# One fp32 copy of the turned tile in place of two fp32r parts, and a second split in the last stage

## The chip, the cores and the metric

The kernel runs on one core of a Trainium2 chip. The metric is the device time of one execution in microseconds, the median over the runs shown. Five engines work side by side and meet at semaphores: TensorE (PE in the rows, its weight loads PEld), VectorE (DVE), ScalarE (ACT), GpSimd (POOL) and SyncE (SP). SyncE computes nothing here; its queue issues nearly all DMAs, in the order of the program.

## The reference

The input x has 4 batches of 1024 tokens with 256 columns. It is normalised by its mean and variance to xn. Two branches read xn, and both are added to x:

```
xn  = (x - mean(x)) / sqrt(var(x) + 1e-5)
q, k, v = xn @ Wq, xn @ Wk, xn @ Wv            # 16 heads of 16 columns
attn = softmax(where(causal, q @ k.T, -inf) / 4)
a = (attn @ v) @ Wo + bo
w_gate, w_up, w_down = lut[gate_idx], lut[up_idx], lut[down_idx]   # table of 16 values
f = (silu(xn @ w_gate.T) * (xn @ w_up.T)) @ w_down.T               # 688 inner columns
out = x + a + f
```

## The kernel before, in words

All products are made in fp32r with an exactness of about twice that type: a value is kept as a high part (the value rounded to fp32r) and a low part (the rest), and a product is three matmuls, high by high, high by low and low by high (`products`, line 501). So everything that a matmul reads is split first: the high part is a copy with a change of type, the low part a subtraction of it from the value.

**Stage 1** goes over eight tiles of 512 tokens. For each, VectorE takes the statistics of x, GpSimd the root, VectorE normalises (`normalise`, line 857), TensorE turns the tile so that its columns lie on the partitions (`turn_tokens`, line 510, into two banks called `ps_xt`), ScalarE copies the high part `xth` out of PSUM (`high`, line 769) and VectorE subtracts it for the low part `xtl` (`low_half`, line 863). TensorE then projects the tile to q, k and v (`project`). Four q/k blocks are split again by ScalarE (line 746) and VectorE (line 868); v is copied out by ScalarE (line 760). The turning of tile n+1 stands in tile n, ahead of its fourth q/k block, and the load of x for tile n+2 is issued by ScalarE's queue early in tile n, once the parts of tile n-2 are stored (line 750).

SyncE stores what the later stages read (`store_tile`, lines 370 to 377), in this order for each tile: `xth` and `xtl` (512 KB each) into `xn_turned`, four q/k blocks of two parts (512 KB each), and v (512 KB). After the sixth tile's stores it loads q, k and v of the first head group (`load_group`, `load_values`, lines 389 and 393), then stores the last two tiles, and loads the second group.

**Stage 2** runs over 16 groups of four heads. Row maxima are found first: TensorE makes the scores for them (line 563), VectorE reduces them (line 920). TensorE makes the scores again, turned, with the maximum as two more rows (line 574); ScalarE takes the exponential (line 796); TensorE multiplies by v (line 653). The steps of neighbouring groups are interleaved in a fixed list, `STEPS`, so that the maxima run one group and more ahead. SyncE loads group g+2 while group g runs. Meanwhile GpSimd picks the feed-forward weights out of the table (lines 1034 and 1036, in `lut_tmp`), and at the end casts their high part `wf_hi` (line 1041). Near the start of the stage SyncE loads `xth3` and `xtl3` of tiles 0 and 1 back (`load_turned`, line 437).

**Stage 3** runs over the eight tiles again, with two sides of buffers. For each, TensorE makes six gate and up products from `xth3` and `xtl3` (`gate_up`, 66 matmuls, line 501), ScalarE takes silu, VectorE multiplies (line 938), and the hidden tile is split by ScalarE (line 827) and VectorE (`hidden_low`, line 945). TensorE then multiplies the hidden parts and the attention context by their weights (`project_out`). The context and 1/sum are loaded by SyncE (lines 462 to 469), multiplied by GpSimd (`cx`, line 1052) one tile ahead, and split by ScalarE (`cxh`) and VectorE (`cxl`, line 958). GpSimd also adds bo to x in four adds (line 1054). VectorE adds the output (line 966) and SyncE stores it. `divide_batch` takes the reciprocal of a batch's sums, on every second tile.

Of the kernel before, what the change touches and what calls it, by code (L numbers as in the profile page):

```python
# [29 lines left out]
P = 128  # L30
# [133 lines left out]
def build(nc, x, wq, wk, wv, wo, bo, lut, gate_idx_t, up_idx_t, down_idx_t, out):  # L164
    with ExitStack() as ctx:
# [19 lines left out]
        v_d = nc.dram_tensor("v_rows", [NG, TPB, P, BLK * DH * HG], F32, kind="Internal").ap()  # L185
        xt_d = nc.dram_tensor("xn_turned", [NT, 2, P, KC, TOK], F32, kind="Internal").ap()
        ctx_d = nc.dram_tensor("context", [B * H, 2 * DH, S], F32, kind="Internal").ap()
# [55 lines left out]
        xth = sided(one, "xth", [P, KC, TOK], F32R)  # L243
        xtl = sided(one, "xtl", [P, KC, TOK], F32R)
        parts = sided(one, "parts", [P, 4, 2, TOK], F32R)
        v_sb = sided(one, "v_sb", [P, GPB, BLK, DH, HG], F32)
# [7 lines left out]

        three = Region(ring.at)
        xth3 = sided(three, "xth3", [P, KC, TOK], F32R)
        xtl3 = sided(three, "xtl3", [P, KC, TOK], F32R)
# [38 lines left out]
        v_stored = [sem(f"v_stored{u}", 16) for u in range(2)]  # L296
        xt_stored = [sem(f"xt_stored{u}", 2 * 16) for u in range(2)]

# [11 lines left out]
        in3_landed = [sem(f"in3_landed{u}") for u in range(2)]  # L310
        xt3_landed = [sem(f"xt3_landed{u}") for u in range(2)]
        sums_landed, recip_done, per_sum_stored = sem("sums_landed"), sem("recip_done"), sem("per_sum_stored")
# [23 lines left out]
        def _(sp):  # L336
# [30 lines left out]
            def store_tile(t, u, n):  # L367
                sp.wait_ge(xtl_done, n + 1)
                for half, src in ((0, xth[u]), (1, xtl[u])):
                    sp.dma_start(xt_d[n, half], src[:].bitcast(F32)).then_inc(xt_stored[u], 16)  # L370
                for w in range(4):
                    sp.wait_ge(part_lo_done, after(part_lo_done, 4 * n + w + 1))
                    rows = qk_d[w // 2, :, bass.ds(t * D + (w % 2) * P, P), u * TOK:(u + 1) * TOK]
                    sp.dma_start(rows.rearrange("k p s -> p k s"), parts[u][:, w].bitcast(F32)).then_inc(qk_stored[u], 16)  # L374
                sp.wait_ge(v_out, after(v_out, n + 1))
                rows = v_d[bass.ds(t * GPB, GPB), u].rearrange("g p n -> p g n")
                sp.dma_start(rows, v_sb[u][:].rearrange("p g k d h -> p g (k d h)")).then_inc(v_stored[u], 16)
# [43 lines left out]
            for u in range(TPB):  # L421
                sp.wait_ge(qk_stored[u], after(qk_stored[u], B * 4 * 16))
                sp.wait_ge(v_stored[u], after(v_stored[u], B * 16))
                sp.wait_ge(xt_stored[u], after(xt_stored[u], B * 2 * 16))

# [8 lines left out]

            def load_turned(u, n):
                for half, dst in ((0, xth3[u]), (1, xtl3[u])):
                    sp.dma_start(dst[:].bitcast(F32), xt_d[n, half]).then_inc(xt3_landed[u], 16)

# [8 lines left out]

            for u in range(TPB):
                load_turned(u, u)
            move_group(0, 0, 0, True)  # L450
            phase2_groups(move_group, 1, NG - 2)
            store_context(NG - 3)
            place_max((NG - 1) % RING3, NG - 1)
# [17 lines left out]
            def store_out(n, u):  # L471
                sp.wait_ge(out_done, after(out_done, BLK * (n + 1)))
                sp.dma_start(orows[n], out_sb[u][:]).then_inc(out_stored[u], 16)

            sp.wait_ge(cx_stored, after(cx_stored, NG * 16))
            sp.wait_ge(pv_done, after(pv_done, NV * NG))
# [3 lines left out]
            with sp.Fori(0, B - 1) as t:  # L480
                divide_batch(t + 1)
                for u in range(TPB):
                    store_out(t * TPB + u, u)
                    load_turned(u, t * TPB + u + TPB)
                    load_context(t + 1, u, t * TPB + u + TPB)
                    load_per_sum(t + 1, u)
# [7 lines left out]
        def _(pe):  # L494
# [11 lines left out]
            def turn_tokens(n, u):  # L506
                pe.wait_ge(xn_done, n + 1)
                for k in range(BLK):
                    for c in range(KC):
                        mm = nc.tensor.transpose(ps_xt[:, c, k * P:(k + 1) * P], xn[u][:, k, c * P:(c + 1) * P], ident[:])  # L510
                mm.then_inc(turned, 1)
# [184 lines left out]
            def gate_up(t, u, n):  # L696
                pe.wait_ge(xt3_landed[u], 2 * 16 * (t + 1))
                for m in range(HT):
                    pe.wait_ge(hid_done, after(hid_done, HT * n + m - 1))
                    tiles = (2 * m, 2 * m + 1) if m < MT else (2 * m,)  # L700
                    for o, tile in enumerate(tiles):
                        mm = products(ps_gu[m % 2][:, o], [(gu_hi[:, c, tile], gu_lo[:, c, tile], xth3[u][:, c], xtl3[u][:, c])
                                                           for c in range(KC)])
                    mm.then_inc(gu_done, 1)
# [31 lines left out]
        def _(act):  # L736
# [5 lines left out]
            def split_tile(t, u, n, more, more2):  # L742
                act.wait_ge(qk_stored[u], after(qk_stored[u], 4 * 16 * t))
                def part_hi(w):
                    act.wait_ge(qk_done, 4 * n + w + 1)
                    nc.scalar.copy(parts[u][:, w, 0], ps_qk[w]).then_inc(part_hi_done, 1)

                if more2:
                    act.wait_ge(xn_done, n + 1)
                    nc.scalar.dma_start(xin[u][:], xrows[n + 2]).then_inc(x_landed[u], 16)  # L750
                part_hi(0)
                part_hi(1)
                if more:
                    high(t, u, n + 1)
                part_hi(2)
                part_hi(3)
                act.wait_ge(v_done, after(v_done, n + 1))
                act.wait_ge(v_stored[u], after(v_stored[u], 16 * t))
                for g in range(GPB):
                    ins = nc.scalar.copy(v_sb[u][:, g].rearrange("p k d h -> p k h d"),  # L760
                                         ps_v[:, :, g * HG * DH:(g + 1) * HG * DH].rearrange("p k (h d) -> p k h d", d=DH))
                ins.then_inc(v_out, 1)

            def high(t, u, n1):

# [6 lines left out]
            nc.scalar.copy(xth[0][:], ps_xt).then_inc(xth_done, 1)  # L772
            with act.Fori(0, B - 1) as t:
                for u in range(TPB):
# [5 lines left out]
            for u in range(TPB):  # L780
                act.wait_ge(qk_stored[u], after(qk_stored[u], B * 4 * 16))
                act.wait_ge(v_stored[u], after(v_stored[u], B * 16))
                act.wait_ge(xt_stored[u], after(xt_stored[u], B * 2 * 16))

# [51 lines left out]
        def _(dve):  # L836
# [105 lines left out]
            def hidden_low(n, m):  # L942
                dve.wait_ge(hid_hi_done, HT * n + m + 1)
                rows = P if m < MT else 64
                nc.vector.tensor_tensor(hid_lo[0:rows, m], hid[m % 2][0:rows], hid_hi[0:rows, m], ALU.subtract).then_inc(hid_lo_done, 1)

            def divide_batch(t):
                dve.wait_ge(sums_landed, 16 * (t + 1))
                nc.vector.reciprocal(batch_sums[:], batch_sums[:]).then_inc(recip_done, 1)

            def finish(t, u, n, more):
                for m in range(HT):
# [3 lines left out]
                    if m == CONTEXT_AT:  # L956
                        dve.wait_ge(cxh_done, n + 1)
                        nc.vector.tensor_tensor(cxl[:], cx[u][:], cxh[:], ALU.subtract).then_inc(cxl_done, 1)
                hidden_low(n, HT - 1)
                if u == 0 and more:  # L960
                    divide_batch(t + 1)
                dve.wait_ge(xb_done, n + 1)
                dve.wait_ge(out_stored[u], after(out_stored[u], 16 * t))
                for b in range(BLK):
                    dve.wait_ge(y_done, after(y_done, BLK * n + b + 1))
                    nc.vector.tensor_tensor(out_sb[u][:, b], ps_y[b], x3[u][:, b], ALU.add).then_inc(out_done, 1)

            divide_batch(0)
            with dve.Fori(0, B - 1) as t:
# [7 lines left out]
        def _(pool):  # L977
# [59 lines left out]
            for u in range(TPB):  # L1037
                pool.wait_ge(qk_stored[u], after(qk_stored[u], B * 4 * 16))
                pool.wait_ge(v_stored[u], after(v_stored[u], B * 16))
                pool.wait_ge(xt_stored[u], after(xt_stored[u], B * 2 * 16))  # L1040
            nc.gpsimd.tensor_copy(wf_hi[:], wf[:]).then_inc(wf_hi_done, 1)


# [4 lines left out]
            pool.wait_ge(pad_done, 1)  # L1048
            with pool.Fori(0, B) as t:
                for u in range(TPB):  # L1050
                    pool.wait_ge(in3_landed[u], 5 * 16 * (t + 1))
                    nc.gpsimd.tensor_tensor(cx[u][:], cx[u][:], per_sum[u][:], ALU.mult).then_inc(cxn_done, 1)  # L1052
                    for b in range(BLK):
                        ins = nc.gpsimd.tensor_tensor(x3[u][:, b], x3[u][:, b], bo_b[:], ALU.add)
                    ins.then_inc(xb_done, 1)

# [25 lines left out]
```

## Time and profile before

| what | value |
|---|---|
| median of 3 runs | 814.81 us (811.91 to 817.04) |
| the profiled execution's own time | 813.19 us |
| its span | 811.4 us |
| busy: PE, DVE, ACT, POOL | 732.5, 526.4, 432.4, 483.8 us |
| DMA moved | 101.79 MB in 72014 packets |
| turned tile stored / loaded | 16 stores of 512 KB (median 8.2 and 8.8 us to landing), 16 loads of 512 KB (4.7 and 6.0 us) |

The profile is of one execution. Its busy times are means over three stages that have different limits, so what a change is worth has to be read in the stage where it acts. A timeline row gives start and duration in microseconds, the engine, the line of the kernel, the operation, what it writes and reads, and in brackets how long the engine had been idle and what ended that. SPq and ACTq are DMA issues.

### The profile page before, as it was taken

What the parts mean: (1) busy time and instruction counts of PE and PEld (TensorE: products, weight loads), DVE (VectorE), ACT (ScalarE), POOL (GpSimd) and SP (SyncE); (2) the same over time, 40 slices, a digit from 0 to 9 for tenths busy, and PEclk for the clock granted to TensorE, in tenths of its full rate; (3) what the DMA queues carried; (4) which work ended last, traced back from release to release, by engine and by line L of the source; (5) the groups of instructions that cost most, each with busy time, mean ns of one, the idle gap of its engine ahead of it and who ended that gap; (6) DMA issues with size and microseconds to landing.
All of it is one profiled execution on the core that took longest, in us unless ns stands there. A gap on an engine that the chain in (4) does not pass through costs nothing.

```text
span 811.4 us, 16393 instructions
## 1 busy us (share of the span) xinstructions
PE 732.5 (90%) x6240; PEld 482.8 (60%) x6240; DVE 526.4 (65%) x646; ACT 432.4 (53%) x790; POOL 483.8 (60%) x180
## 2 busy tenths in 40 slices
PE   3999868998998988899898899888899999999998
PEld 3877735444444444444444444443369988998897
DVE  5666487777787787777778778777025544455343
ACT  2444403776677667667667766767742332224322
POOL 3521999999999999999999991000005321333030
PEclk9999855999999999999999999999999999999999
DMA  8999997146247436525624633700034254324400
GB/s 255 342 390 399 326 294 186 38 94 118 43 80 118 61 61 118 82 59 99 113 44 85 119 57 66 118 28 2 34 123 145 77 158 158 95 76 146 155 26 26
DMA packets 72014, 101.79 MB, mean 125 GB/s; under 512 B 24544, under 2 KB 47376, under 8 KB 71952
## 3 DMA queue, kind: packets, MB, share of 16 engines
q1 hardware_dynamic: 68784, 97.80, 47.2%
q10 hardware_dynamic: 3168, 3.15, 1.2%
q8 instruction: 41, 0.67, 0.4%
q14 instruction: 21, 0.17, 0.1%
HBM read 58.09 MB, written 42.21 MB: 124 GB/s over the span
## 4 chain that ended last, share of the span: by engine, by line
PE 77%; ACT 7%; DVE 6%; DMA 5%; SPq 3%; issue 2%; POOL 0%; DVEq 0%; ACTq 0%; POOLq 0%
PE ps L501 31%; PE ps L653 18%; PE ps L563 15%; ACT ering L796 6%; PE ps L574 6%; PE ps L549 6%; DVE mx L920 5%; DMA xin<-in_L_attn_x 2%; SPq L389 1%; DMA context<-ctx_sb 1%; DMA kst<-qk_parts 1%; SPq L374 1%; DMA w_raw<-in_L_attn_Wo 1%; PE ps L510 1%; PE ps L639 0%
## 5 line engine op out<-in xcount | busy, mean ns | idle before, releaser
L920 DVE TENSOR_REDUCE mx<-ps 128x2 f32<-128x1024 f32 (+2 forms) x320 | 349.7, 1116 | 103.0 <-PE ps L549 58.7
L796 ACT ACTIVATE ering<-ps 128x512 f32<-128x512 f32 x576 | 307.9, 602 | 173.7 <-PE ps L549 139.2
L563 PE MATMUL ps<-kst,qst 48*128 48x512 f32 (+3 forms) x768 | 240.0, 424 | 53.7 <-ACT ering L796 30.0
L1034 POOL TENSOR_SCALAR lut_tmp<-idx,lut_b 128x1408 f32<-128x1408 int32 (+1 forms) x45 | 232.5, 5167 | 4.6
L563 PEld LDWEIGHTS ps<-kst,qst 48*128 48x128 f32 x768 | 115.5, 196 | 193.1 <-DVE mx L920 75.0
L574 PE MATMUL ps<-qst,kst 50*128 50x512 f32 (+3 forms) x768 | 226.4, 394 | 4.1 <-ACT ering L796 4.1
L653 PE MATMUL ps<-ering,vg 128*32 128x512 f32 (+3 forms) x1536 | 163.2, 513 | 0.0
L1036 POOL TENSOR_TENSOR wf<-wf,lut_tmp 128x1408 f32<-128x1408 f32 (+1 forms) x45 | 147.7, 3281 | 3.7
L574 PEld LDWEIGHTS ps<-qst,kst 50*128 50x128 f32 x768 | 114.7, 189 | 16.5 <-ACT ering L796 15.1
L1052 POOL TENSOR_TENSOR cx<-cx,per_sum 128x1024 f32<-128x1024 f32 x8 | 19.8, 2479 | 123.5 <-DMA per_sum<-one_over_sums 123.5
L938 DVE TENSOR_TENSOR hid<-ps,gated 128x512 f32<-128x512 f32 x40 | 27.7, 692 | 96.0 <-ACT gated L814 96.0
L814 ACT ACTIVATE gated<-ps 128x512 f32<-128x512 f32 (+1 forms) x48 | 28.6, 596 | 111.7 <-PE ps L501 111.7
L501 PE MATMUL ps<-xth,wf_lo 128*128 128x512 f32 x176 | 69.9, 397 | 0.0
L501 PE MATMUL ps<-xtl,wf_hi 128*128 128x512 f32 x176 | 69.7, 396 | 0.0
L501 PE MATMUL ps<-xth,wf_hi 128*128 128x512 f32 x176 | 68.6, 390 | 1.1 <-ACT ctx_sb L802 1.1
L1046 POOL MEMSET hid_hi<- 64x512 f32 x1 | 0.5, 524 | 105.5 <-PE ps L653 105.5
L653 PEld LDWEIGHTS ps<-ering,vg 128*32 128x32 f32 x1536 | 44.8, 145 | 29.4 <-issue 17.6
L549 PE MATMUL ps<-mask_qk,ident_b 64*128 64x128 bf16 (+2 forms) x768 | 61.5, 232 | 0.0
L501 PE MATMUL ps<-wf_lo,hid_hi 128*128 128x256 f32 x192 | 54.1, 282 | 0.0
L501 PE MATMUL ps<-wf_hi,hid_lo 128*128 128x256 f32 x192 | 53.8, 280 | 0.0
L501 PE MATMUL ps<-wf_hi,hid_hi 128*128 128x256 f32 x192 | 53.8, 280 | 0.0
L549 PE MATMUL ps<-mask_kq,ident_b 64*128 64x128 bf16 (+2 forms) x640 | 53.8, 234 | 0.0
(80 smaller groups left out, 925.3 us busy)
## 6 DMA issues: line engine op xcount, KB each, us to landing
qk_parts<-parts SPq DMA_DIRECT2D x32, 512.0 KB, 8.5
qst<-qk_parts SPq DMA_DIRECT2D x96, 128.0 KB, 4.5
kst<-qk_parts SPq DMA_DIRECT2D x96, 128.0 KB, 6.6
context<-ctx_sb SPq DMA_DIRECT2D x16, 512.0 KB, 6.3
xn_turned<-xth SPq DMA_DIRECT2D x8, 512.0 KB, 8.2
xn_turned<-xtl SPq DMA_DIRECT2D x8, 512.0 KB, 8.8
v_rows<-v_sb SPq DMA_DIRECT2D x8, 512.0 KB, 9.8
vg<-v_rows SPq DMA_DIRECT2D x32, 128.0 KB, 6.0
```

The costliest lines, as they stand in the source:

```text
L501: mm = nc.tensor.matmul(dst, left, right, start=start and i == 0, stop=stop and i == n - 1)
L549: return nc.tensor.matmul(dst[:, :, c0:c1], ident_b[rows, slot], moving, start=False, stop=bool(half), skip_group_check=True)
L563: return nc.tensor.matmul(ps_m[i % MBANKS][:, p, o * w:(o + 1) * w], qst[r][rows, heads[o] // PAIR, qb * P:(qb + 1) * P], kst[r][rows, hea ...
L574: return nc.tensor.matmul(score_bank(r, slot_of(u))[:, col:col + w], kst[r][rows, h // PAIR, j * P:(j + 1) * P], qst[r][rows, h // PAIR, q ...
L653: mm = nc.tensor.matmul(ps_cx[32 * h:32 * h + 2 * DH, q0 % 512:q0 % 512 + w], vg[r][:, j, :, h], e, start=v in (0, HALVES[0] + 1), stop=v ...
L796: nc.scalar.activation(ering[:, u % ERING], score_bank(r, slot_of(u)), ACT.Exp, scale=SCALE).then_inc(exp_done, 1)
L814: nc.scalar.activation(gated[m % 2][0:rows], ps_gu[m % 2][0:rows, 0], ACT.Silu).then_inc(gated_done, 1)
L920: nc.vector.tensor_reduce(dst, ps_m[i % MBANKS][:, :, 0:n * w].rearrange("p e (h k) -> p e h k", k=w), AX.X, ALU.max).then_inc(reduced, 1)
L938: nc.vector.tensor_tensor(hid[m % 2][:], ps_gu[m % 2][:, 1], gated[m % 2][:], ALU.mult).then_inc(hid_done, 1)
L1034: then(nc.gpsimd.tensor_scalar(dst, idx[:, c0:c1], float(v), lut_b[:, v:v + 1], ALU.is_equal, ALU.mult))
L1036: then(nc.gpsimd.tensor_tensor(wf[:, c0:c1], wf[:, c0:c1], picked, ALU.add))
L1052: nc.gpsimd.tensor_tensor(cx[u][:], cx[u][:], per_sum[u][:], ALU.mult).then_inc(cxn_done, 1)
```

## The change

In stage 1 ScalarE makes a second copy of the turned banks, `xt`, as plain fp32, after VectorE has taken the low half (`keep_turned`); it stands between the fourth q/k part and the v copies. SyncE stores that one tile of 512 KB in place of the two parts. TensorE's turning of a tile now also waits until the copy of the tile before is made, and the high copy no longer waits for the store of an earlier tile (the new copy does).

In stage 3 one buffer `xt3`, where `lut_tmp` was, takes the loaded tile. GpSimd copies its high part to `xth3` and VectorE subtracts it for `xtl3`; `gate_up` waits for the latter. The load of tile 0 is issued once `wf_hi` is cast, that of tile 1 after the last context store and ahead of the context loads, each later one once VectorE has split the tile before. GpSimd's loop over the batches is written out.

```diff
-        xt_d = nc.dram_tensor("xn_turned", [NT, 2, P, KC, TOK], F32, kind="Internal").ap()
+        xt_d = nc.dram_tensor("xn_turned", [NT, P, KC, TOK], F32, kind="Internal").ap()
...
+        xt3 = Region(start_of["lut_tmp"])("xt3", [P, KC, TOK], F32)
...
             def store_tile(t, u, n):
-                sp.wait_ge(xtl_done, n + 1)
-                for half, src in ((0, xth[u]), (1, xtl[u])):
-                    sp.dma_start(xt_d[n, half], src[:].bitcast(F32)).then_inc(xt_stored[u], 16)
+                sp.wait_ge(xt_out, n + 1)
+                sp.dma_start(xt_d[n], xt[u][:]).then_inc(xt_stored[u], 16)
...
-            def load_turned(u, n):
-                for half, dst in ((0, xth3[u]), (1, xtl3[u])):
-                    sp.dma_start(dst[:].bitcast(F32), xt_d[n, half]).then_inc(xt3_landed[u], 16)
+            def load_turned(n):
+                sp.wait_ge(xtl3_done, n)
+                sp.dma_start(xt3[:], xt_d[n]).then_inc(xt3_landed, 16)
...
-            for u in range(TPB):
-                load_turned(u, u)
             move_group(0, 0, 0, True)
             phase2_groups(move_group, 1, NG - 2)
+            sp.wait_ge(wf_hi_done, 1)
+            sp.dma_start(xt3[:], xt_d[0]).then_inc(xt3_landed, 16)
             store_context(NG - 3)
...
+            load_turned(1)
             sp.wait_ge(cx_stored, after(cx_stored, NG * 16))
...
                 for u in range(TPB):
+                    load_turned(t * TPB + u + TPB)
                     store_out(t * TPB + u, u)
-                    load_turned(u, t * TPB + u + TPB)
                     load_context(t + 1, u, t * TPB + u + TPB)
...
             def turn_tokens(n, u):
                 pe.wait_ge(xn_done, n + 1)
+                if not isinstance(n, int) or n > 0:
+                    pe.wait_ge(xt_out, n)
...
             def gate_up(t, u, n):
-                pe.wait_ge(xt3_landed[u], 2 * 16 * (t + 1))
+                pe.wait_ge(xtl3_done, n + 1)
...
                 part_hi(3)
+                if more:
+                    keep_turned(t, u, n + 1)
                 act.wait_ge(v_done, after(v_done, n + 1))
...
-                act.wait_ge(xt_stored[1 - u], after(xt_stored[1 - u], 2 * 16 * (t + u)))
                 nc.scalar.copy(xth[1 - u][:], ps_xt).then_inc(xth_done, 1)
+
+            def keep_turned(t, u, n1):
+
+                act.wait_ge(xt_stored[1 - u], after(xt_stored[1 - u], 16 * (t + u)))
+                act.wait_ge(xtl_done, n1 + 1)
+                nc.scalar.copy(xt[1 - u][:], ps_xt).then_inc(xt_out, 1)
...
+            def turned_low(u, n):
+                dve.wait_ge(xth3_done, n + 1)
+                nc.vector.tensor_tensor(xtl3[u][:], xt3[:], xth3[u][:], ALU.subtract).then_inc(xtl3_done, 1)
...
                 hidden_low(n, HT - 1)
+                if u == 0 or more:
+                    turned_low(1 - u, n + 1)
                 if u == 0 and more:
                     divide_batch(t + 1)
...
+            def turned_high(u, n):
+                pool.wait_ge(xt3_landed, 16 * (n + 1))
+                nc.gpsimd.tensor_copy(xth3[u][:], xt3[:]).then_inc(xth3_done, 1)
+                pool.wait_ge(xth3_done, n + 1)
+
+            turned_high(0, 0)
...
+            def finish(t, u, n, more):
+                pool.wait_ge(in3_landed[u], 5 * 16 * (t + 1))
+                nc.gpsimd.tensor_tensor(cx[u][:], cx[u][:], per_sum[u][:], ALU.mult).then_inc(cxn_done, 1)
+                for b in range(BLK):
+                    ins = nc.gpsimd.tensor_tensor(x3[u][:, b], x3[u][:, b], bo_b[:], ALU.add)
+                ins.then_inc(xb_done, 1)
+                if more:
+
+                    pool.wait_ge(gu_done, HT * n)
+                    turned_high(1 - u, n + 1)
```

## Rows read from the trace of the kernel before

**Rows 1.** Chain that ended last: start and duration in us, engine and line

```profile
30.00 0.97 PE ps L510 x8
39.40 1.08 PE ps L510 x8
...
66.40 8.94 DMA xin<-in_L_attn_x
...
80.77 1.09 PE ps L510 x8
...
113.50 7.24 DMA kst<-qk_parts
...
595.52 211.05 PE ps L501 x1287
```

**Rows 2.** Timeline of VectorE, stage 1 and the first maxima

```profile
75.36 1.41 DVE L843 BATCH_NORM_STATS2 stat<-xin 128x6 f32<-128x256 f32 x4 [1.07 <-DMA xin<-in_L_attn_x]
...
119.20 0.22 DVE L923 TENSOR_REDUCE neg_mx<-mx 128x32 f32<-128x64 f32 x1
121.85 0.69 DVE L920 TENSOR_REDUCE mx<-ps 128x4 f32<-128x512 f32 x1 [2.43 <-PE ps L549]
```

**Rows 3.** Windows: length, busy by engine, granted clock, DMA share, GB/s

```profile
60.00:70.00 10.00, 9.23 (x56) 7.79 (x54) 6.29 (x17) 5.02 (x9) 1.21 (x2) 1.00 1.05 400
...
600.00:610.00 10.00, 10.00 (x45) 8.19 (x44) 3.88 (x6) 3.64 (x7) 1.12 (x1) 1.00 0.75 226
```

**Rows 4.** Timeline of ScalarE, VectorE and SyncE, a middle and the last tile

```profile
61.83 1.08 ACT L746 CAST parts<-ps 128x512 fp32r<-128x512 f32 x2
61.97 1.23 DVE L863 TENSOR_TENSOR xtl<-ps,xth 128x1024 fp32r<-128x1024 f32 x1 [1.11 <-ACT xth L769]
...
94.55 1.96 ACT L760 COPY v_sb<-ps 128x256 f32<-128x256 f32 x4 [2.23 <-PE ps L501]
...
102.72 1.24 SPq L377 DMA_DIRECT2D v_rows<-v_sb  x1
```

**Rows 5.** Groups by line: count, busy us, mean ns, idle before in us

```profile
L1054 POOL TENSOR_TENSOR x<-x,bo_b 128x256 f32<-128x256 f32 x32 | 38.6, 1233 | 0.0
...
L958 DVE TENSOR_TENSOR cxl<-cx,cxh 128x1024 fp32r<-128x1024 f32 x8 | 15.2, 1895 | 0.0
...
L769 ACT CAST xth<-ps 128x1024 fp32r<-128x1024 f32 x7 | 7.1, 1015 | 16.8 <-PE ps L510 16.8
...
L1041 POOL CAST wf_hi<-wf 128x4352 fp32r<-128x4352 f32 x1 | 3.8, 3812 | 0.1
```

**Rows 6.** Timeline of SyncE and GpSimd, end of stage 2, start of stage 3

```profile
485.19 3.81 POOL L1041 CAST wf_hi<-wf 128x4352 fp32r<-128x4352 f32 x1
...
531.13 2.47 SPq L403 DMA_DIRECT2D qst<-mx_turned  x4
...
595.12 0.34 SPq L407 DMA_DIRECT2D context<-ctx_sb  x1
...
597.72 1.43 SPq L462 DMA_DIRECT2D cx<-context  x2
...
608.88 2.40 POOL L1052 TENSOR_TENSOR cx<-cx,per_sum 128x1024 f32<-128x1024 f32 x1 [13.23 <-DMA per_sum<-one_over_sums]
...
637.27 2.40 POOL L1052 TENSOR_TENSOR cx<-cx,per_sum 128x1024 f32<-128x1024 f32 x1 [15.76 <-DMA per_sum<-one_over_sums]
```

**Rows 7.** Timeline of VectorE, stage 3

```profile
616.23 3.30 DVE L945 TENSOR_TENSOR hid_lo<-hid,hid_hi 128x512 fp32r<-128x512 f32 x2
...
718.29 3.41 DVE L958 TENSOR_TENSOR cxl<-cx,cxh 128x1024 fp32r<-128x1024 f32 x1
...
722.35 1.83 DVE L945 TENSOR_TENSOR hid_lo<-hid,hid_hi 128x512 fp32r<-128x512 f32 x2
...
797.73 1.22 DVE L958 TENSOR_TENSOR cxl<-cx,cxh 128x1024 fp32r<-128x1024 f32 x1
```

**Rows 8.** Timeline of TensorE, the first gate product of stage 3's second tile

```profile
622.08 0.40 PE L501 MATMUL ps<-xth,wf_hi 128*128 128x512 f32 x1
```

More of the change, by code:

```diff
@@ L244, in build @@
         xtl = sided(one, "xtl", [P, KC, TOK], F32R)
+        xt = sided(one, "xt", [P, KC, TOK], F32)
         parts = sided(one, "parts", [P, 4, 2, TOK], F32R)
@@ L296, in build @@
         v_stored = [sem(f"v_stored{u}", 16) for u in range(2)]
-        xt_stored = [sem(f"xt_stored{u}", 2 * 16) for u in range(2)]
+        xt_stored = [sem(f"xt_stored{u}", 16) for u in range(2)]
+        xt_out = sem("xt_out")
         stacks_landed = [sem(f"stacks_landed{r}") for r in range(RING3)]
@@ L310, in build @@
         in3_landed = [sem(f"in3_landed{u}") for u in range(2)]
-        xt3_landed = [sem(f"xt3_landed{u}") for u in range(2)]
+        xt3_landed, xth3_done, xtl3_done = sem("xt3_landed"), sem("xth3_done"), sem("xtl3_done")
         sums_landed, recip_done, per_sum_stored = sem("sums_landed"), sem("recip_done"), sem("per_sum_stored")
@@ L423, in _ @@
                 sp.wait_ge(v_stored[u], after(v_stored[u], B * 16))
-                sp.wait_ge(xt_stored[u], after(xt_stored[u], B * 2 * 16))
+                sp.wait_ge(xt_stored[u], after(xt_stored[u], B * 16))
             def move_group(t, r, g, first=False):
@@ L767, in high @@
                 act.wait_ge(v_done, after(v_done, n1 - 1))
-                act.wait_ge(xt_stored[1 - u], after(xt_stored[1 - u], 2 * 16 * (t + u)))
                 nc.scalar.copy(xth[1 - u][:], ps_xt).then_inc(xth_done, 1)
+            def keep_turned(t, u, n1):
+                act.wait_ge(xt_stored[1 - u], after(xt_stored[1 - u], 16 * (t + u)))
+                act.wait_ge(xtl_done, n1 + 1)
+                nc.scalar.copy(xt[1 - u][:], ps_xt).then_inc(xt_out, 1)
             act.wait_ge(turned, after(turned, 1))
             nc.scalar.copy(xth[0][:], ps_xt).then_inc(xth_done, 1)
+            act.wait_ge(xtl_done, 1)
+            nc.scalar.copy(xt[0][:], ps_xt).then_inc(xt_out, 1)
             with act.Fori(0, B - 1) as t:
@@ L782, in _ @@
                 act.wait_ge(v_stored[u], after(v_stored[u], B * 16))
-                act.wait_ge(xt_stored[u], after(xt_stored[u], B * 2 * 16))
+                act.wait_ge(xt_stored[u], after(xt_stored[u], B * 16))
             def exponentials(t, r, g, first=False):
@@ L966, in finish @@
                     nc.vector.tensor_tensor(out_sb[u][:, b], ps_y[b], x3[u][:, b], ALU.add).then_inc(out_done, 1)
+            turned_low(0, 0)
             divide_batch(0)
@@ L1039, in _ @@
                 pool.wait_ge(v_stored[u], after(v_stored[u], B * 16))
-                pool.wait_ge(xt_stored[u], after(xt_stored[u], B * 2 * 16))
+                pool.wait_ge(xt_stored[u], after(xt_stored[u], B * 16))
             nc.gpsimd.tensor_copy(wf_hi[:], wf[:]).then_inc(wf_hi_done, 1)
+            def turned_high(u, n):
[3 more added lines that the diff above has]
+            turned_high(0, 0)
             pool.wait_ge(wf_done, 1)
@@ L1048, in _ @@
             pool.wait_ge(pad_done, 1)
[L1049 to L1055, printed above, removed]
+            def finish(t, u, n, more):
[7 more added lines that the diff above has]
+                    turned_high(1 - u, n + 1)
+            for n in range(NT):
+                finish(n // TPB, n % TPB, n, n + 1 < NT)
 _ORDER = ("L0_attn_x", "L0_attn_Wq", "L0_attn_Wk", "L0_attn_Wv", "L0_attn_Wo", "L0_attn_bo", "L0_ffn_lut",
```

## The prediction, made before the change was run

> **What bounds the kernel now.** I read the chain of waits first, then the windows of ten microseconds, then the timelines of VectorE, SyncE and ScalarE around the places that these name.
>
> The chain has three stages. In the first (to about 96 us) TensorE turns and projects eight tiles of 512 tokens. A tile costs TensorE 9.40 us where nothing is late: from one turning to the next, 30.00 to 39.40. From there to the seventh tile's turning at 80.77 four tiles take 41.37 us, which is 3.77 us more than 4 x 9.40 [rows 1]. What is late is the load of x: the chain waits 8.94 us for it to land [rows 1], VectorE idles before the statistics in four tiles (1.07 us in the one shown) [rows 2], and the turning waits for what follows from them. The load is late because the 16 DMA engines are full: busy share 1.05, 400 GB/s [rows 3]. By the shapes in the code a tile moves eight pieces of 512 KB: two of the turned tile, four of q and k, one of v, one of x, 4.19 MB. At 400 GB/s that is 10.5 us, close to the 10.3 us that those tiles take.
>
> Between the first and second stage the backlog is seen again. The chain goes through SyncE's issues and ends in the load of kst for the second head group, 7.24 us from 113.50 [rows 1]. ScalarE had the last v out at 96.51, but SyncE issues its store only at 102.72 and the q and k loads of group 1 after it [rows 4]. VectorE, which sets the pace of the first group's maxima, finishes at 119.42 and gets the next one at 121.85: 2.43 us idle [rows 2].
>
> In the second stage no instruction that the change touches is on the chain. The third is one unbroken run of 211.05 us of matmuls [rows 1]: nothing can be gained there, only lost.
>
> **Part by part.** *Stores, stage 1.* Eight stores of 512 KB go, 4.19 MB before the kst load at 113.50. At 400 GB/s that is 10.5 us of DMA time, bounds 0 (the time is issue and latency, not bytes) and 10.5. A tile then moves 3.67 MB, 9.2 us at 400 GB/s, under TensorE's 9.40 by little. So x lands sooner, but on engines nearly full still. Bounds of the gain: 0 and the 3.77 us worked out above. As the need drops just under the 400 GB/s that the row shows, I take 3.0.
>
> The Trainium skill, "DMA: Bandwidth & Descriptors", section "Bandwidth", puts the HBM side at about 358 GB/s a core. An estimate by that page: 3.67 MB would take 10.25 us, the tile stays DMA-bound and the 3.0 shrinks to nearly nothing; the trace disagrees with the limit at 400 GB/s [rows 3], and the measurement decides.
>
> *The kst gap.* With the start of stage 2 moved by 3.0, VectorE would end group 0 at about 116.4, and kst must have landed before that to save the gap; it must come 4.3 us sooner or more. The SyncE lag of 6.2 us (96.51 to 102.72) shrinks with the bytes, and of the 10.5 us all but 3.0 is left for it. Bounds 0 and 2.43; I take 2.4, since 4.3 is well under 10.5.
>
> *ScalarE, stage 1.* One more 128x1024 copy from PSUM per tile, priced by the xth cast of that shape: 1.015 us [rows 5], bounds 0 and 1.015 on the path. It stands between the last q/k part and the v copies, where ScalarE idles 2.23 us for TensorE [rows 4]. It must wait for VectorE's low half, which ends at 63.20 where those parts end at 62.91 [rows 4]: 0.29 and 1.015 make 1.3, which fits in 2.23, so nothing. If that cover went, v copies and with them the next load of x would be late by the rest. The wait that is new on TensorE (a turning after the copy of the one before) asks for a copy that ScalarE writes ahead of the v parts of an earlier tile, long done by then. SyncE's new wait for that copy comes after its wait for the v of the tile before, which ScalarE writes later: nothing is held in its queue.
>
> *SyncE and the loads.* Sixteen turned loads become eight. Two tiles' loads leave the start of stage 2, where the chain does not pass. The first new one waits for wf_hi, cast by 489.0, and is reached after the placed maxima of 531.13 [rows 6], so group stores and the placed maxima behind it lose nothing. The second now stands ahead of the context loads of tiles 0 and 1: it goes after the context store of 595.12, and those loads began at 597.72 [rows 6]. Cost: 0.52 MB at the 226 GB/s of the ten microseconds behind it [rows 3], 2.3 us at most, 0 at least because the queue stood empty for the 2.6 us between. What it delays is the context of tile 0, multiplied by GpSimd from 608.88 [rows 6].
>
> *GpSimd, stage 3.* Eight copies of 128x1024. The wf_hi cast, 4352 columns in 3.812 us [rows 5], gives 0.90; the upper bound is 1.23 x 4 = 4.9, four adds that cover the same 1024 columns [rows 5]. I take 0.90, the same operation. It comes behind the adds, early in the tile before the one that needs it; behind it stands only the next context product, which waits for its loads (15.76 us of idle ahead of that of tile 2) [rows 6], so 0.90 or 4.9 is hidden.
>
> *VectorE, stage 3.* Eight subtractions of 128x1024. The first runs before stage 3. The nearest row is cxl, the same shape and operands: 1.22 at its shortest, 3.41 at its longest [rows 7], mean 1.895 [rows 5]; I take 1.9. Each comes after the last hid_lo and must end before TensorE's next gate product. In tile 0 hid_lo ends at 619.53 [rows 7] and that product starts at 622.08 [rows 8]: 2.55 us of room. In tile 4 it ends at 724.18 [rows 7]; four tiles of 26.4 (211.05 / 8) after 622.08 is 727.7: 3.5. So 1.9 fits alone. Behind it stand the reciprocal and the output adds, whose banks TensorE wants only after the next tile's gate products.
>
> Tile 0 is the exception: there GpSimd adds are under way and the context loads are behind the turned one. Two hid_lo took 3.30 there against 1.83 in tile 4 [rows 7], so 1.9 may become 3.41: 0.9 over. Add a delay of the context of 0 to 2.3, since its split comes ahead of hid_lo on VectorE. Bounds of the stall: 0 and 3.2; I take 1.0.
>
> The long and the short cxl tell of sharing: 3.41 us beside GpSimd's product, 1.22 with GpSimd idle [rows 7]. The Trainium skill, "SBUF — State Buffer", section "Who interferes with whom", says that a VectorE instruction with two SBUF inputs and a GpSimd instruction reading SBUF block each other whole, the later one waiting. The trace agrees in kind. By that rule one add of 1.23 ahead of a 1.22 subtraction makes 2.45, and the stall at tile 0 would be nothing without the DMA's delay.
>
> *Sum.* 3.0 + 2.4 - 1.0 = 4.4 us off the profiled execution's 813.19 (span 811.4): 808.8. The median of the runs shown, 814.81, stands 1.6 above it: 810.4.
>
> **The rivals.**
> *The DMA engines stay full.* The need of 3.67 MB in 9.40 us is 390 GB/s of 400, so x may land as late as now. For it: a load landing depends on what is queued, not on the mean. Against: SyncE's backlog grows only when the need is over 400. Then 0 to 2.4 from kst less 1.0 to 3.2: 813 to 818, at the middle 815.
>
> *All the relief arrives.* 3.77 + 2.43, no stall at tile 0: 6.2 us, 808.6. More would need the DMA relief to show where the chain is VectorE's maxima, which no row suggests; with the runs' own scatter of 2 to 3 us it can reach 804.
>
> *Slower: the second split arrives late at every tile.* In place of a loaded xtl, TensorE waits for VectorE at seven boundaries. Place: between the last hid_lo and the gate product. If the subtraction waits out two GpSimd adds of 1.23 and still runs 3.41, it takes 5.9 us, 3.3 over tile 0's room; seven times that is 23. Less the 5.4 gained elsewhere: 832. It decides against the change once each stall passes 5.4 / 7 = 0.8 us, that is from subtractions of 3.35 us in rooms like tile 0's and 4.3 in rooms like tile 4's. For it: the GpSimd adds of the next tile are still going when hid_lo ends. Against: the longest row is 3.41, and fewer bytes bring those adds sooner, not later.
>
> *The change does not do what it says.* Fewer bytes need not be less time if the engines are full of the q/k stores' pieces; that is the first rival's result, by 815.
>
> **From cases to numbers.** The forecast 0.55 (810.4, own range 807 to 814); engines stay full 0.24 (815); all arrives 0.14 (808.6, 804 at best); late at each tile 0.07 (832). The range 804 to 817 takes in the first three nearly whole and leaves the fourth and about 0.1 of the others. A change of 1% (8.1 us) is about what can be told here from none: under 806.7 lies nearly all of "arrives" that scatter lowers and a fifth of the forecast, 0.16; over 823 only the last case, 0.07; within, 0.77.
>
> **What would show it.** Right: turnings 9.4 to 9.7 us apart through 80 us; statistics without idle for x; the last v store issued within 2 us of its copies; no VectorE idle of 2 us between the first two groups' maxima; ScalarE's new copy before the v copies, which start as long after TensorE as now; about 1 us of TensorE idle at most at the second gate product and none later. Wrong: turnings still 10.3 us apart with the DMA share at 1.05; TensorE waiting for xtl at later tiles; an idle of VectorE for group 1 as long as now. The forecast falls if x is late for another reason than bytes, or if the turned load ahead of the context loads delays them by more than 2.3 us.

## The result, and the profile after

The median fell from 815.72 to 810.53 us, timed on one chip. The medians differ by 5.2 us; the ratio, which is estimated from the single runs and is not the quotient of the medians, is 0.9935 (95% interval 0.9914 to 0.9956), which is 5.3 us less, 3.6 to 7.0. The profiled execution took 811.2 us, its span 809.4; that is only 2.0 us under the profiled one of before, and where the rest went is told below.

The chain of waits of the changed kernel (start and duration in us, engine and line):

```profile
20.68 0.87 PE ps L515 x8
29.98 0.89 PE ps L515 x8
39.30 0.99 PE ps L515 x8
48.72 0.87 PE ps L515 x8
...
54.38 8.40 DMA xin<-in_L_attn_x
...
77.73 0.95 PE ps L515 x8
...
593.22 211.36 PE ps L504 x1287
```

The turnings stay 9.3 to 9.4 us apart to 48.72, one later step is longer (ScalarE's high copies that follow them start at 59.03 and 69.34), and the seventh comes at 77.73, 3.04 earlier than before [rows 1]. One load of x is still on the chain. No load of kst is: the chain goes from the last projections, over a wait of 2.10 us, into TensorE's and VectorE's first maxima.

The page's count of all DMA, and one window of stage 1 (length, busy by engine, granted clock, DMA share, GB/s):

```profile
DMA packets 69711, 93.41 MB, mean 115 GB/s; under 512 B 24288, under 2 KB 47120, under 8 KB 69648
```

```profile
60.00:70.00 10.00, 9.22 (x56) 7.86 (x55) 6.78 (x17) 5.74 (x11) 1.21 (x2) 1.00 1.06 383
```

The 8.4 MB are gone (101.79 MB before). The DMA share in the window is 1.06 where it was 1.05, at 383 GB/s in place of 400 [rows 3]: the engines are as full. A load of x lands sooner all the same, 7.8 us after its issue in place of 8.7 (medians).

Timelines of VectorE, ScalarE and SyncE, stage 1 and the step into stage 2 (start, duration, engine, line, operation, tiles, and in brackets the idle time before and what ended it):

```profile
62.80 1.41 DVE L857 BATCH_NORM_STATS2 stat<-xin 128x6 f32<-128x256 f32 x4 [0.90 <-DMA xin<-in_L_attn_x]
...
115.94 0.22 DVE L937 TENSOR_REDUCE neg_mx<-mx 128x32 f32<-128x64 f32 x1
116.07 0.68 DVE L934 TENSOR_REDUCE mx<-ps 128x4 f32<-128x512 f32 x1
```

```profile
61.39 1.01 ACT L781 COPY xt<-ps 128x1024 f32<-128x1024 f32 x1 [0.36 <-DVE xtl L877]
63.27 0.62 ACT L767 COPY v_sb<-ps 128x256 f32<-128x256 f32 x1 [0.86 <-PE ps L504]
...
91.37 1.96 ACT L767 COPY v_sb<-ps 128x256 f32<-128x256 f32 x4 [2.23 <-PE ps L504]
```

```profile
94.54 1.24 SPq L379 DMA_DIRECT2D v_rows<-v_sb  x1
```

VectorE idles for x once, 0.90 us, where it did so in four tiles. The first reduction of group 1 follows the negated maxima at once (2.43 us of idle before [rows 2]). The last v store is issued 1.2 us behind its copies, which end at 93.33; before it was 6.2 [rows 4]. ScalarE's new copy stands ahead of v copies for which it still waits 0.86 us.

Stage 3, groups by line (count, busy us, mean ns, idle before) and the timelines of VectorE, GpSimd, SyncE and TensorE around the second tile:

```profile
L963 DVE TENSOR_TENSOR xtl<-xt,xth 128x1024 fp32r<-128x1024 f32 x8 | 9.7, 1209 | 0.0
L1066 POOL CAST xth<-xt 128x1024 fp32r<-128x1024 f32 x8 | 9.4, 1181 | 89.7 <-DMA xt<-xn_turned 89.7
```

```profile
611.60 1.00 DVE L959 TENSOR_TENSOR hid_lo<-hid,hid_hi 128x512 fp32r<-128x512 f32 x1 [2.81 <-ACT hid_hi L841]
612.52 1.76 DVE L976 TENSOR_TENSOR cxl<-cx,cxh 128x1024 fp32r<-128x1024 f32 x1
614.93 3.60 DVE L959 TENSOR_TENSOR hid_lo<-hid,hid_hi 128x512 fp32r<-128x512 f32 x2
618.45 1.21 DVE L963 TENSOR_TENSOR xtl<-xt,xth 128x1024 fp32r<-128x1024 f32 x1
```

```profile
607.56 2.40 POOL L1079 TENSOR_TENSOR cx<-cx,per_sum 128x1024 f32<-128x1024 f32 x1 [14.15 <-DMA per_sum<-one_over_sums]
...
613.15 2.03 POOL L1066 CAST xth<-xt 128x1024 fp32r<-128x1024 f32 x1
...
617.94 4.41 POOL L1081 TENSOR_TENSOR x<-x,bo_b 128x256 f32<-128x256 f32 x4
```

```profile
593.24 0.43 SPq L439 DMA_DIRECT2D xt<-xn_turned  x1
595.73 1.42 SPq L464 DMA_DIRECT2D cx<-context  x2
```

```profile
620.10 0.40 PE L504 MATMUL ps<-xth,wf_hi 128*128 128x512 f32 x1
```

The subtraction takes 1.21 us in every tile. In the tightest one it ends at 619.66, and the gate product that needs it starts at 620.10: 0.44 us of room. From the end of hid_lo, 618.53, to that product there were 1.57 us, where the prediction read 2.55. GpSimd's first context product comes 14.34 us after the start of stage 3, 0.98 later than before (13.36 [rows 1, 6]).

**One table for all kernels.** Each execution is cut at marks of its own trace: stage 1 from the first turning to the last v copies, the first maxima from there to group 1's first reduction, stage 2 from there to stage 3's first gate product, stage 3 to the last output add. All in us; the ratio is to the kernel before on the same chip, estimated from the single runs.

| kernel | stage 1 | first maxima | stage 2 | stage 3 | ratio (95%) |
|---|---|---|---|---|---|
| before | 73.85 | 27.30 | 473.67 | 211.16 | |
| before, again (e10) | 73.80 | 25.90 | 476.00 | 211.18 | |
| changed | 70.69 | 24.70 | 477.15 | 211.48 | 0.9935 (0.9914 to 0.9956) |
| changed, again (e9) | 70.84 | 24.63 | 480.14 | 211.93 | 0.9945 (0.9915 to 0.9974) |
| e1 stored twice | 73.32 | 28.07 | 478.35 | 211.46 | 1.0009 (0.9981 to 1.0037) |
| e2 high part only | 71.07 | 24.63 | 479.64 | 211.70 | 0.9942 (0.9914 to 0.9969) |
| e3 two issues | 70.52 | 25.33 | 475.42 | 211.18 | 0.9949 (0.9923 to 0.9976) |
| e4 before, loads early | 73.54 | 24.63 | 479.93 | 211.17 | 0.9976 (0.9947 to 1.0004) |
| e5 wait filled | 70.78 | 24.42 | 476.42 | 211.41 | 0.9929 (0.9899 to 0.9959) |
| e6 changed, loads early | 70.98 | 24.63 | 477.30 | 211.18 | 0.9979 (0.9948 to 1.0010) |
| e7 subtracted twice | 70.88 | 25.02 | 475.55 | 212.47 | 0.9957 (0.9923 to 0.9991) |
| e8 beats filled | 70.80 | 26.04 | 473.55 | 211.18 | 0.9934 (0.9901 to 0.9967) |

Stage 1 splits the kernels cleanly: 73.3 to 73.9 where 1 MB of the turned tile is stored for each tile, 70.5 to 71.1 where half of that is. Stage 2 does not: it varies by 6.6 us, and the two executions of the changed kernel alone differ by 3.0. Stage 3 takes 211.16 to 211.18 in the kernel before; with the change it takes the same in three executions (e3, e6, e8), and up to 0.8 us more in the unedited ones.

### The profile page after: what moved, and what is told of

It reads as the page before. It is cut to its first block, busy times and chain, and to the rows that moved or that the text cites. A ratio compares the mean times of both kernels' runs of the same rounds, so it can differ in the third digit from the quotient of the medians.

```text
span 809.4 us, 16392 instructions
## 1 busy us (share of the span) xinstructions
PE 735.3 (91%) x6240; PEld 484.2 (60%) x6240; DVE 536.4 (66%) x654; ACT 441.0 (54%) x798; POOL 491.0 (61%) x188
## 2 busy tenths in 40 slices
DMA packets 69711, 93.41 MB, mean 115 GB/s; under 512 B 24288, under 2 KB 47120, under 8 KB 69648
## 4 chain that ended last, share of the span: by engine, by line
PE 79%; DVE 7%; ACT 7%; DMA 4%; issue 2%; POOL 0%; DVEq 0%; ACTq 0%; POOLq 0%
PE ps L504 33%; PE ps L658 18%; PE ps L568 15%; ACT ering L810 7%; DVE mx L934 6%; PE ps L579 6%; PE ps L554 6%; DMA context<-ctx_sb 2%; DMA xin<-in_L_attn_x 2%; PE ps L515 1%; PE ps L644 0%; DVE stat L857 0%; DVE xn L871 0%; POOL rstd L1038 0%; ACT ctx_sb L816 0%
## 5 line engine op out<-in xcount | busy, mean ns | idle before, releaser
L1066 POOL CAST xth<-xt 128x1024 fp32r<-128x1024 f32 x8 | 9.4, 1181 | 89.7 <-DMA xt<-xn_turned 89.7
```

## Experiments

**Is it the bytes of the store?** The theory of the prediction is that x was late because of bytes. The rivals are the number of issues, and the work taken off or put on the engines.

e1: the changed kernel, but the tile is stored a second time, to a tensor that nothing reads.

```diff
-sp.dma_start(xt_d[n], xt[u][:]).then_inc(xt_stored[u], 16)
+for dst in (xt_d, xt_d2):
+    sp.dma_start(dst[n], xt[u][:]).then_inc(xt_stored[u], 16)
```

> The changed kernel, but SyncE stores the fp32 tile a second time, to a tensor that nobody reads: the eight stores of 512 KB that the change removed are back, all else stays. If the gain is the DMA time of those stores: x is late again (turnings about 10.3 us apart after the third tile, the seventh near 80.8), the first reduction of group 1 near 121, and the time is back within 2 us of the kernel before (ratio 0.998 to 1.003). If the gain lay in the loads that moved away from the start of the second stage, or in the third stage: it stays at about 0.9935.

Measured: 816.52 us, ratio 1.0009; the whole gain is gone. VectorE's timeline has both old waits back:

```profile
74.14 1.41 DVE L859 BATCH_NORM_STATS2 stat<-xin 128x6 f32<-128x256 f32 x4 [1.39 <-DMA xin<-in_L_attn_x]
...
117.93 0.22 DVE L939 TENSOR_REDUCE neg_mx<-mx 128x32 f32<-128x64 f32 x1
121.40 0.69 DVE L936 TENSOR_REDUCE mx<-ps 128x4 f32<-128x512 f32 x1 [3.25 <-PE ps L556]
```

VectorE waits for x in four tiles, 3.3 us in all (changed kernel: one, 0.9), and 3.25 us for group 1. In e1 all the added work is still done, and the loads of the last stage stand where the change put them, so the gain did not come from their move.

e2: the kernel before, storing only the high part and loading it into both buffers; the low part is left out of stage 3's products. It has neither the new copy nor a second split.

```diff
-for half, src in ((0, xth[u]), (1, xtl[u])):
+for half, src in ((0, xth[u]),):
...
-for half, dst in ((0, xth3[u]), (1, xtl3[u])):
+for half, dst in ((0, xth3[u]), (0, xtl3[u])):
```

> The kernel before, storing the high part of the turned tile alone; the third stage loads that part into both buffers, so the low part is left out of its products. The bytes of the first stage are those of the change, without ScalarE's extra copy and without the second split. If these two cost nothing, as the trace of the changed kernel says: ratio 0.993, turnings and first reduction of group 1 as in the changed kernel (77.7 and 116). If they hide a cost of 1 us or more: 0.992 or lower.

Measured: 811.39 us, ratio 0.9942, with the stage 1 and the first maxima of the changed kernel. Without the added instructions nothing more is gained, so copy and second split cost nothing that these timings can tell. Its stage 3 is 0.5 us longer than that of the kernel before, a point taken up below.

e3: the changed kernel, each store as two DMAs of 64 partitions: the issues of before, the bytes of after.

```diff
-sp.dma_start(xt_d[n], xt[u][:]).then_inc(xt_stored[u], 16)
+for p in (0, 64):
+    sp.dma_start(xt_d[n, p:p + 64], xt[u][p:p + 64]).then_inc(xt_stored[u], 16)
```

> The changed kernel with the one store of 512 KB issued as two of 256 KB (64 partitions each): bytes of the change, number of issues in SyncE's queue as before. If bytes decide: ratio 0.993 to 0.995, seventh turning near 77.8. If the number of issues in SyncE's queue decides: back to 0.998 to 1.003.

Measured: 812.09 us, ratio 0.9949; stage 1 took 70.52 us. The number of issues is not the cause; e1 and e3 together leave the bytes. The packets that carry them come and go with them (69711 in the changed kernel, 70864 in e1), and no run tells the two apart.

**Is the wait for kst a gain of its own?** e4: the kernel before, with group 1's loads and the values' load put ahead of the last two tiles' stores on SyncE.

```diff
+load_group(1, 1)
+load_values(1, 1)
 for u in range(TPB):
     store_tile(B - 1, u, (B - 1) * TPB + u)
-load_group(1, 1)
-load_values(1, 1)
```

> The kernel before with the loads of head group 1 issued ahead of the last two tiles' stores, bytes unchanged. The wait of the first maxima for kst (2.43 us of VectorE's idle) should go and the first stage stay as it was: VectorE's first reduction of group 1 near 119.4 in place of 121.85, ratio 0.996 to 0.998. If the wait at 121 is something else than that load, or the late stores hold the placed maxima: 1.000 or more.

Measured: 815.31 us, ratio 0.9976 (2.0 us less, from 4.3 less to 0.3 more). Stage 1 stays at 73.54, and VectorE goes straight on:

```profile
118.39 0.22 DVE L923 TENSOR_REDUCE neg_mx<-mx 128x32 f32<-128x64 f32 x1
118.52 0.68 DVE L920 TENSOR_REDUCE mx<-ps 128x4 f32<-128x512 f32 x1
```

The order of issue alone closes the gap. Whether the time falls with it stays open: the ratio's interval reaches no change, and the medians, 815.31 and 815.40 for the kernel before there, differ by 0.1. e6 is the same edit in the changed kernel.

> The changed kernel with group 1's loads and the values' store put ahead of the last two tiles' stores of stage 1. Theory (the change has closed the gap at group 1's scores already): TensorE still takes group 1's first scores without a wait, the first reduction follows the negated maxima at once, and the ratio to the kernel before is that of the change, 0.994, give or take 0.003. Rival (the change only moved the wait, and loads are still behind stores somewhere): the time falls by a further 1 to 2 us, to about 0.992, and the first exponential comes over 1 us earlier, counted from the first turning.

Measured: 812.15 us against 813.51 for the kernel before there, ratio 0.9979 (0.9948 to 1.0010). This missed the expected 0.994, give or take 0.003: the interval holds 1 and not the change's own 0.9935, though it overlaps that ratio's interval. The unedited changed kernel was not timed beside it, so whether the new order costs something is open. The rival's further 1 to 2 us did not come either. In the trace the first maxima take 24.63 us, as in the changed kernel, and the first exponential comes 103.55 us after the first turning (changed kernel 103.33): no gap was left to close.

e10 is the kernel before, unedited.

> The kernel before once more, one profile. Theory (what the change takes away is there in every execution of the kernel before): from the first turning to the seventh 59.2 to 60.1 us, the copies of the last values 3 us later than in the changed kernel counted from the first turning, and VectorE idle for 2 to 3.3 us between the negated maxima and the first reduction of group 1. Rival (these belong to the one execution that was profiled): under 1 us of that gap, or turnings under 58 us apart. Where the granted clock falls after 140 us is expected to differ from the first profile.

Measured: 814.61 us. First turning to seventh 60.01 us, and the copies of the last v 3.1 us later than in the changed kernel, counted from the first turning: that part is steady. The gap is not:

```profile
120.20 0.22 DVE L923 TENSOR_REDUCE neg_mx<-mx 128x32 f32<-128x64 f32 x1
120.92 0.69 DVE L920 TENSOR_REDUCE mx<-ps 128x4 f32<-128x512 f32 x1 [0.49 <-PE ps L549]
```

0.49 us here, 2.43 in the first execution of this kernel: this expectation missed. Over the first maxima as a whole the change is worth 25.90 - 24.70 = 1.2 against this execution and 2.6 against the first.

**Where did the lead of the profiled execution go?** At the first placed maxima (SyncE's second DMA issue of the kind in [rows 6]) the changed kernel was 5.59 us ahead of before, 118.08 against 123.67; at the second 3.39, at the last 0.76. Windows of the changed kernel show the granted clock at 0.5, that is 1.2 GHz of 2.4, from 95 us to 141, and again below 1 at 200 to 210, where before was at 1. The kernel before has the first stretch too, from 98 us, and it ends at the same time, 141 us, though its exponentials began 5.6 us later. Two ways of keeping TensorE occupied ahead of and inside the first stretch were tried. e5 fills its wait between the stages with nine products into a bank that nobody reads:

```diff
+idle_moving = w_hi[:, 0].rearrange("p c d -> p (c d)")
+for _ in range(9):
+    nc.tensor.matmul(ps_qk[0], w_hi[:, 0, 0, 0:P], idle_moving, start=True, stop=True)
```

> The changed kernel with nine matmuls of 128x512 that nobody reads, in TensorE's 2.1 us wait between the last projection and the first maxima. In six traces the granted clock falls to half some 2 us after that wait and comes back only 12 to 18 us after the first exponentials. If the wait is what brings the clock down: the clock stays at 1.0 from 94 to 142 and the first group of the second stage loses its slow part, 1 to 3 us, ratio 0.990 to 0.992 against the kernel before. If it is the thin work of the first maxima (TensorE waits there for VectorE): the clock falls all the same, a little later, and the time stays at 0.9935.

e8 is e5 with two more such products behind each pair of the first maxima.

```diff
+def fill():
+    for _ in range(2):
+        nc.tensor.matmul(ps_cx, w_hi[:, 0, 0, 0:P], idle_moving, start=True, stop=True)
```

> As the run with the wait filled, and two more matmuls of 128x512 that nobody reads behind each pair of maxima until the first scores. If the clock stays at full speed: such a pair has about 0.6 us of TensorE work and 0.47 more in VectorE's 1.13 us, nothing is lost and the first exponential stays near 124 us, ratio 0.989 to 0.992. If the clock falls nevertheless: 0.86 us more at half speed in each of 26 steps, some 15 us, ratio 1.01.

Measured: 810.60 us (ratio 0.9929) and 811.54 (0.9934); neither differs from the change, and the 0.989 to 0.992 that was expected of a full clock did not come. Windows of e5, then of e8 (the granted clock is the third number from the end):

```profile
95.00:100.00 5.00, 3.58 (x26) 1.72 (x26) 5.00 (x6) 0.00 (x0) 4.81 (x3) 0.75 1.06 410
...
130.00:135.00 5.00, 4.60 (x33) 2.66 (x33) 4.01 (x4) 2.81 (x6) 4.82 (x3) 0.50 0.89 115
```

```profile
95.00:100.00 5.00, 4.95 (x37) 2.65 (x36) 3.33 (x4) 0.14 (x1) 4.92 (x2) 1.00 1.06 406
...
130.00:135.00 5.00, 4.42 (x36) 3.04 (x31) 3.28 (x4) 3.18 (x6) 4.91 (x2) 0.50 1.02 141
```

In e5 the clock fell all the same, at 97 instead of 94 us. In e8, where TensorE was busy 4.95 of 5.00 us, it stayed at 1.00 until 129 us, and stage 2 was the shortest of the table, 473.55 us. But the added products lengthened the first maxima by 1.3 us, and the median gained nothing. A faster clock among the first maxima pays little: VectorE is busy 4.8 to 4.9 of every 5.00 us there in the changed kernel (95 to 115 us), and sets their pace.

e9 is the changed kernel, unedited.

> The changed kernel once more. If the part of the gain that its trace gives back between 118 and 210 us is scatter of the clock: the first exponential again 5 to 6 us before that of the kernel before, but the steps from one group's placed maxima to the next are long (over 29.3 us) at other groups than the first three, and the ratio is again 0.992 to 0.995. If the change itself gives it back: the first three steps are again 31.6, 29.7 and 31.0 us.

Measured: 811.34 us, ratio 0.9945. This time the lead lasted longer: the last placed maxima came at 554.80 us, 5.1 ahead of before (559.91), or 4.5 counted from the first turning. Then it went in the last group: stage 3 began at 595.68, before at 595.52. Windows of e9 and of the first profile of the changed kernel:

```profile
580.00:585.00 5.00, 4.85 (x26) 1.57 (x28) 0.00 (x0) 2.36 (x5) 0.00 (x0) 0.50 0.01 3
```

```profile
580.00:585.00 5.00, 5.00 (x37) 1.86 (x37) 0.00 (x0) 3.92 (x8) 0.00 (x0) 1.00 0.00 0
```

The same kernel loses its lead at groups 1 to 3 in one execution and in the last group in another, each time in a stretch of low granted clock. Such a stretch is no mark of the change: the kernel before had 0.69 at 580 to 585 us and, in e10, 0.50 at 585 to 590. So the change has not lengthened stage 2 at a fixed place. What makes the clock fall at a given group is not settled.

**How near is the second split to costing something?** e7: the changed kernel with the subtraction made twice in seven tiles, the first time into a buffer that nobody reads.

```diff
+if twice:
+    nc.vector.tensor_tensor(spare3[:], xt3[:], xth3[u][:], ALU.subtract)
 nc.vector.tensor_tensor(xtl3[u][:], xt3[:], xth3[u][:], ALU.subtract)
```

> The changed kernel with the last stage's subtraction made a second time, into a buffer that nobody reads, ahead of the one that counts, in seven of the eight tiles. The trace of the changed kernel has xtl ready 0.44 us before the second tile's gate product and 2 us and more before the later ones. If the second split is hidden at all boundaries with that room: about 0.7 us more, at the first boundary alone, ratio 0.994 to 0.995. If the boundaries bind already: 1.2 us more at each of seven, 8 us, ratio 1.003.

Measured: 813.00 us, ratio 0.9957 (0.9923 to 0.9991), which the medians do not tell from the change. The trace does. TensorE's waits in stage 3 (us in total, times, longest), and GpSimd beside it:

```profile
PE ps L505 <- ACT ctx_sb L817: 1.1, 1, 1.1
PE ps L505 <- DVE xtl L966: 0.7, 1, 0.7
```

```profile
618.56 5.54 POOL L1084 TENSOR_TENSOR x<-x,bo_b 128x256 f32<-128x256 f32 x4
```

A second 1.21 us on VectorE overruns the 0.44 us of room by about 0.77, and TensorE waits 0.7, at the first boundary alone; at the other six the room holds both. Stage 3 is 1.0 us longer than in the changed kernel.

## Why the prediction came out as it did

The predicted median, 810.4, stands beside 810.5, and the steps of stage 1 were right in place and kind. But one step failed, several sizes were off, and two errors cancelled, so that the number came out this near is in part luck.

**Stores, stage 1.** Sized 3.0 of 3.77; measured 3.04 at the seventh turning, 3.1 at the last v copies. The reason given, bytes, is what e1 to e3 show; the 3.0 between its bounds was a choice. Of its signs, "statistics without idle for x" missed: 0.90 us in one tile remained (3.4 in four before), and so did "turnings 9.4 to 9.7 us apart", by one step. "A need just under what the engines give" is thus right as a description: the share stays at 1.06. The prediction named about 358 GB/s as the limit of a core from the Trainium skill, "DMA: Bandwidth & Descriptors", section "Bandwidth", and let the measured 400 decide. That section says of the figure that it holds with two cores streaming, and measured up to 425 GB/s for one alone. This kernel uses one core, and its windows of 383 to 410 GB/s lie above the first and below the second.

**The kst gap.** Taken at 2.4; 2.60 against the execution that was read, 1.2 against the other one. The term was sized from a single profile of a wait that varies from 0.49 to 2.43 us in the unedited kernel.

**ScalarE, SyncE, GpSimd.** The copy (1.014 us) is hidden, with 0.86 us of ScalarE's wait for TensorE left over. The context's delay, bounded by 0 and 2.3, was 0.98 and, in e9, 1.42 us (14.78 after stage 3's start against 13.36), of which the order of SyncE's queue makes 0.3 (below). GpSimd's cast took 1.04 us, not 0.90, and 1.18 and 2.03 in two tiles; hidden as forecast. In tile 0, though, it was not hidden in idle time, as the prediction read from tile 2 (15.76 us): behind the long cast the next context product started at once.

**VectorE's subtraction: mis-sized.** 1.9 was the mean of cxl, of which the long ones run beside GpSimd. The new one took 1.21, about the shortest cxl, in all eight tiles, GpSimd at work (tile 0) or not.

**The stall at tile 0: the step that failed.** It put 1.0 us on TensorE's gate product of the next tile. TensorE did not wait there: 0.44 us were left. Stage 3 grew all the same in these two executions, by 0.32 us in the profile and 0.77 in e9. In e9 this row of the waits names the place; the columns are total, times and longest:

```profile
PEld ps L504 <- DVE hid_lo L959: 0.4, 1, 0.4
```

ScalarE's split of the context stands ahead of the fourth hidden slice; when the context is late, VectorE waits longer for that slice (2.81 us in the profile and 3.27 in e9), and the down product of tile 0 waits for VectorE (0.2 us for cxl in the profile; 0.4 for hid_lo and 0.2 for cxl in e9). The kernel before:

```profile
612.91 1.00 DVE L945 TENSOR_TENSOR hid_lo<-hid,hid_hi 128x512 fp32r<-128x512 f32 x1 [1.84 <-ACT hid_hi L827]
```

In e3, e6 and e8, which have the same stage 3, VectorE waited 2.11 to 2.48 us there, and stage 3 took 211.18 us, as before. So the cost sits earlier than predicted, is smaller, and is not there in every execution. Nor is it mainly from the turned load in SyncE's queue. That load is worth 0.3 us: the context loads are issued 2.51 us after stage 3's start (593.22 to 595.73), 2.20 before [rows 1, 6]. From that issue to GpSimd's product it took 11.83 us in the changed kernel, 12.28 in e9 and 11.19 in e6, 11.16 before; but 12.39 in e2, which has the old order, and there stage 3 is 0.5 us longer too. Why these landings vary was not tried.

**The sum.** 4.4 us off the profiled 813.19 gave 808.8; the profiled execution took 811.2. The sum carried the lead at stage 2's start to the end unchanged, and stage 2's length proved to vary by 6.6 us. The 1.6 us added to go from the profiled execution to the median was as wrong the other way: after the change, the median lies 0.7 below the profiled one. Told in medians, the base of 814.81 from three runs was 0.9 too low (815.72 with twenty), and the gain of 4.4 was 0.8 too small. The gain by the ratios, 5.3 and in e9 4.5 us, is that of stage 1 (3.0) with what the gap gives (1.2 to 2.6), less stage 3's growth (0 to 0.8): 3.4 to 5.6. That the gap's part lasts to the end is not shown: e4 closes the gap, but its ratio's interval reaches 1, and its median lies 0.1 us below that of the kernel before there.

**The rivals.** "Engines stay full" had its premise right, the share at 1.06, and its conclusion wrong. "Late at every tile" fell: the longest step was 1.21 us, and even twice that held up TensorE once (e7). "All the relief arrives" (6.2) lies inside the interval of the first comparison, but the 0.90 us of wait for x speaks against it.

## What to carry to other kernels

Where a stage's DMA engines are full and its loads are late, taking bytes out of the stores pays back in the loads behind them, even while the engines go on showing full (one 512 KB piece of eight per tile gave 3.0 us here); compare the bytes needed per tile with what the engines move in the compute time of a tile. Work to recompute what is not stored cost nothing measurable here, where its engine waits anyway and its input is early; the room left is read from the end of the new instruction to the start of its reader (0.44 us at the tightest place here, which twice the work overran). A gain of some us in a kernel whose clock dips at varying places is read from medians and from marks inside the steady stages, not from the ends of two profiles.

## What the runs showed of the hardware

In the changed kernel the projections ended at 91.3 us, and the granted clock fell from 1.00 to 0.50 (2.4 to 1.2 GHz) at 94, while VectorE set the pace of the maxima; in the other executions without added products it fell 2 to 5 us behind the projections. In all twelve it came back at 136 to 148 us, 12 to 18 us after the first exponentials had begun. It fell again in single groups later, at other ones in another execution of the same kernel. With TensorE kept busy (e8) it stayed at 1.00 until 129 us, at no net gain.

VectorE and GpSimd hold each other up in both directions. The new subtraction was never stretched, GpSimd was. Four of its adds took 3.27 us in tile 0, 4.41 beside one subtraction and 5.54 beside two (e7), 1.13 us for each further 1.21. Just ahead of it VectorE had paid: two hid_lo took 3.60 us beside GpSimd, 1.45 at their shortest. The Trainium skill, "SBUF — State Buffer", section "Who interferes with whom", says that the order of issue decides who is blocked. The added time on GpSimd, nearly the whole subtraction, agrees: the first of the four adds started at 617.94, while hid_lo was still running, and took 2.32 us, past the end of the subtraction.
